# A ViT layer on one core: a reordered fill, an empty fifth tile slot, a last norm in two parts, early table loads, and split last stores

## The chip, the core and the metric

The kernel runs on one core of one Trainium2 chip. The metric is the device time of one execution in microseconds (us). The core has five engines, each with its own stream of instructions in a fixed order: PE (TensorE, matmuls), DVE (VectorE), ACT (ScalarE), POOL (GpSimd) and SP (SyncE, here only the issuing of DMAs). They meet at semaphores: `wait_ge(s, v)` stops an engine until a count has been reached, and everything behind that wait in its stream stops too.

## The reference, cut to what matters

Per image (64 images of 224 x 224 x 3, cut into 14 x 14 patches, so 196 tokens of 192 features), all in float32:

```python
h = patches(x) @ W_tok + b_tok                        # 196 x 768 @ 768 x 192
# attention: a circular roll of softmaxed head scores, and two projections
n = layernorm(h)
z = softmax_over_tokens(n @ W_A)                      # 12 heads
out[i] = sum_j z[(j - i) % 196] / 196 * (n @ W_V)[j]  # a circular correlation
h = h + out @ W_proj + b_proj
# soft mixture of 8 experts x 4 slots
Xn = l2norm(layernorm(h));  logits = Xn @ l2norm(slots) * scale
D = softmax(logits, over tokens);  C = softmax(logits, over slots)
Y = C @ expert_up(gelu(expert_down(D.T @ Xn)))
h = h + Y
```

## The kernel before

Images are handled in 16 quads of four. The correlation is done as products with cosine and sine tables. The work of a quad is spread over the steps of a software pipeline: in step s, PE does the attention of quad s, the mixture of quad s-1, the first products of quad s+1 (`forward`, `heads`, `turn_heads`, `head_tokens`), and up to seven tiles of the patch embedding for later quads. `HB` is the PSUM bank of the tiles.

A tile n is 64 x 2 tokens: DVE transposes its pixels (`turn(n)`, L714), PE multiplies it with `w_tok` (`embed(n)`, six products), DVE adds the bias and writes the rows (`rows(n)`, L726). There are 98 tiles, seven to a group of raw pixels. `x_raw` has two buffers of one group each, filled by `load_x` (on SP); the first tiles of group 2 have an extra buffer in the space of `h1_rows` (`x_lead`). The fill (before step 0) does the first `FILL = 14 + LEAD` tiles. Its loads are cut in `CHUNKS`: 0 and 1 are group 0, 2 and 3 are group 1, and 4 is the lead of group 2. `tiles_of_steps` deals the other tiles to the slots (s, t) of the steps in order, seven to a step, and skips those in `SKIP`. Slot t of a step is a fixed place in PE's stream: slot 4 stands between `project(s, 2)` and `heads(s+1)`, slot 5 before `head_tokens(s+1)`, slot 6 after `combine(s-1)`, at the end. When the tiles have run out, slots named in `WARM` are given six products whose result nobody reads (`keep_warm`).

Rows are moved from `h_rows` (64 tokens to a partition range) to `h` (a token order for the attention) by small DMAs, `move_h`, two for each half image and piece (L382); SP issues them, and ACT shares those of quad 0. The layer norm of quad k begins with `norm_stats(k, i)` on DVE (L735), which waits for the moves. All orders are written out by hand in the `step`, `first_step` and `last_step` function of each engine. After the attention, `residual(k, i)` (L804, L809) writes `h1` and its statistics, `unit_moments(k)` (DVE) makes variances, `roots(k)` (POOL, L475) takes the powers for a quad at once, `unit_scale(k)` (DVE, L825 to L830) makes the scales, and `unit(k, i)` (ACT, L590) applies them. The mixture follows: `turn_units`, `logits`, `turn_logits`, `dispatch_exp` (ACT, L604), `slot_inputs`, `expert_down`, `gelu` (ACT, L627), `expert_up`, `combine` (PE), `output(k, i)` (DVE, L873), and the store. ACT needs another function table for Exp than for Gelu, so each step has two table loads. Matmuls are all issued by one helper and have its line L1008 in the profile.

## Time and profile before

| | us |
|---|---|
| median of 3 runs (656.55 to 658.7) | 657.29 |
| the profiled execution, its own time | 657.77 |
| its span, first to last record | 656.0 |
| PE busy | 617.0 (94%) |
| DVE, ACT, POOL busy | 476.1, 356.4, 341.4 |

The profile is of one execution. Its times are from the start of the span. A matmul of float32 has several records, so that a tile's six products show as x12, and their ends are modelled: the start of the next instruction says when PE was really free. An engine's row ends with its idle time before it and who ended it, in brackets.

### The profile page before, as it was taken

The numbers are of one execution on the slowest core, as the hardware profiler recorded it, in microseconds if no ns is written. First come the engines' busy times: TensorE is split into PE (matmuls) and PEld (weight loads), VectorE is DVE, ScalarE is ACT, GpSimd is POOL, SyncE is SP. The second block draws the span as 40 slices with busy tenths as digits, with TensorE's granted clock in tenths as the row PEclk, the third lists the DMA queues.
The fourth block names the chain that finished last, engine by engine and source line by source line (L and its number), as shares of the span: only waits on it lengthen the run. The fifth ranks groups of instructions, "written<-read, shape, count | busy, mean of one in ns | idle before, by whom it ended". The sixth has DMA issues, their size and how long they took to land.

```text
span 656.0 us, 16762 instructions
## 1 busy us (share of the span) xinstructions
PE 617.0 (94%) x6232; PEld 574.3 (88%) x6232; DVE 476.1 (73%) x1389; ACT 356.4 (54%) x881; POOL 341.4 (52%) x363
## 2 busy tenths in 40 slices
PE   2958899999999999999999999999999999999983
PEld 2957889999999999999998999999998889999872
DVE  1543777788787879788787878878785969685732
ACT  0004245656565665655566565656566768586551
POOL 0015657456564546647454645656455767685410
PEclk9979999999999999999999999999999999999997
DMA  9981818081735537634638264453020212010011
GB/s 243 267 169 31 185 24 189 14 182 56 156 94 113 131 71 161 130 88 92 131 66 178 51 132 104 87 125 65 6 62 15 54 22 61 15 40 17 23 37 38
DMA packets 39250, 61.10 MB, mean 93 GB/s; under 512 B 4545, under 2 KB 36098, under 8 KB 36226
## 3 DMA queue, kind: packets, MB, share of 16 engines
q1 hardware_dynamic: 34608, 53.39, 37.5%
q10 hardware_dynamic: 4562, 6.64, 4.2%
q8 instruction: 50, 0.82, 0.6%
q14 instruction: 30, 0.25, 0.1%
HBM read 40.75 MB, written 9.63 MB: 77 GB/s over the span
## 4 chain that ended last, share of the span: by engine, by line
PE 76%; POOL 7%; DVE 6%; issue 4%; DMA 2%; ACT 2%; ACTq 1%; DVEq 0%; POOLq 0%
PE bank L1008 70%; PE bank L1139 3%; POOL mix_t_lo L470 2%; POOL sumdif L448 1%; DMA x_raw<-in_x 1%; POOL sumdif L449 1%; DMA h<-h_rows 1%; DVE h_rows L873 1%; DVE st L735 1%; POOL sm L440 1%; ACTq L382 1%; POOL u_spec L464 1%; DVE x_t L714 1%; PE bank L1060 1%; PE bank L1179 0%
## 5 line engine op out<-in xcount | busy, mean ns | idle before, releaser
L1008 PE MATMUL bank<-w_tok,x_t 128*128 128x192 f32 x1368 | 251.2, 335 | 20.1 <-DVE x_t L714 12.4
L1008 PEld LDWEIGHTS bank<-w_tok,x_t 128*128 128x128 f32 x1368 | 226.0, 194 | 28.2 <-DMA b_tok<-in_tok_b 12.4
L470 POOL TENSOR_TENSOR mix_t_lo<-mix,mix_t_hi 96x392 fp32r<-96x392 f32 x64 | 65.2, 1019 | 82.1 <-ACT mix_t_hi L581 82.0
L714 DVE STREAM_TRANSPOSE x_t<-x_raw 128x768 f32<-128x768 f32 x95 | 91.7, 967 | 16.6 <-DMA x_raw<-in_x 16.6
L464 POOL TENSOR_TENSOR u_spec<-v_own,v_cross 98x384 f32<-98x384 f32 x64 | 64.3, 1005 | 52.3 <-DVE v_cross L783 52.0
L475 POOL TENSOR_TENSOR sm<-sm,halves 98x16 f32<-98x16 f32 x16 | 46.6, 2912 | 68.4 <-DVE sm L820 68.4
L533 ACT ACTIVATE xln<-h,sm 98x192 f32<-98x192 f32 x128 | 62.6, 540 | 25.4 <-DVE sm L761 25.4
L590 ACT ACTIVATE xn<-h_rows,sm 98x192 f32<-98x192 f32 x128 | 61.3, 542 | 25.1 <-DVE sm L830 25.1
L1008 PE MATMUL bank<-w_p_hi,mix_t_hi 96*98 96x192 f32 (+1 forms) x256 | 70.1, 274 | 1.1 <-POOL mix_t_lo L470 0.7
L1008 PE MATMUL bank<-w_v_hi,spec_hi 96*98 96x192 f32 x256 | 67.7, 264 | 2.2 <-DVE v_cross L783 1.7
L726 DVE TENSOR_TENSOR h_rows<-bank,b_tok 128x192 f32<-128x192 f32 x98 | 33.6, 343 | 46.9 <-PE bank L1008 46.9
L1008 PE MATMUL bank<-w_p_hi,mix_t_lo 96*98 96x192 f32 x256 | 65.2, 255 | 0.0
L1008 PE MATMUL bank<-w_p_lo,mix_t_hi 96*98 96x192 f32 (+1 forms) x256 | 64.7, 253 | 0.0
L1008 PE MATMUL bank<-w_v_hi,spec_lo 96*98 96x192 f32 x256 | 64.6, 252 | 0.0
L1008 PE MATMUL bank<-w_v_lo,spec_hi 96*98 96x192 f32 x256 | 64.5, 252 | 0.0
L440 POOL TENSOR_TENSOR sm<-sm,neg_halves 98x8 f32<-98x8 f32 x16 | 26.4, 1648 | 72.9 <-DVE sm L756 72.9
L457 POOL TENSOR_TENSOR spec_lo<-spec,spec_hi 96x392 fp32r<-96x392 f32 x64 | 64.2, 1024 | 0.0
L804 DVE TENSOR_TENSOR h_rows<-bank,h 98x384 f32<-98x384 f32 x64 | 35.3, 551 | 34.3 <-PE bank L1008 34.3
L1008 PE MATMUL bank<-pack,u_spec 98*96 98x98 f32 x512 | 54.3, 248 | 0.0
L1008 PEld LDWEIGHTS bank<-w_p_hi,mix_t_hi 96*98 96x98 f32 (+1 forms) x256 | 42.1, 165 | 11.4 <-issue 8.0
L1008 PEld LDWEIGHTS bank<-pack,u_spec 98*96 98x96 f32 x512 | 50.1, 164 | 1.2 <-issue 1.2
L1008 PE MATMUL bank<-pack,sumdif 98*96 98x98 f32 x512 | 49.2, 248 | 1.1 <-POOL sumdif L449 1.1
(118 smaller groups left out, 1287.4 us busy)
## 6 DMA issues: line engine op xcount, KB each, us to landing
x_raw<-in_x SPq DMA_DIRECT2D x88, 336.0 KB, 8.0
out<-h_rows SPq DMA_DIRECT2D x64, 147.0 KB
h<-h_rows SPq DMA_DIRECT2D x224, 36.8 KB
x_raw<-in_x SPq DMA_DIRECT2D x12, 192.0 KB, 9.2
x_raw<-in_x ACTq DMA_DIRECT2D x12, 192.0 KB, 11.2
pack<-in_pack ACTq DMA_DIRECT2D x1, 1198.0 KB
x_raw<-in_x SPq DMA_DIRECT2D x8, 144.0 KB, 8.6
x_raw<-in_x ACTq DMA_DIRECT2D x8, 144.0 KB, 10.1
```

Source lines behind the costliest of these rows:

```text
L440: nc.gpsimd.tensor_tensor(sm[:, 1, :, :], sm[:, 3, :, :], neg_halves[0:HALF, :, :], ALU.pow).then_inc(s_rstd, 1)
L457: nc.gpsimd.tensor_tensor(lo[:, :, :], spec[i][:, :, :], hi[:, :, :].bitcast(F32), ALU.subtract).then_inc(s_spec_lo, 1)
L464: nc.gpsimd.tensor_tensor(u_spec[i % 2][:, :, :], v_own[i % 2][:, :, :], v_cross[i % 2][:, :, :], ALU.add).then_inc(s_u, 1)
L470: nc.gpsimd.tensor_tensor(lo[0:CH, :, :], mix[i % 2][:, :, :], hi[0:CH, :, :].bitcast(F32), ALU.subtract).then_inc(s_mix_lo, 1)
L475: nc.gpsimd.tensor_tensor(sm2[:, 5:7, :, :], sm2[:, 2:4, :, :], halves[0:HALF, :, :, :], ALU.pow).then_inc(s_root, 1)
L533: last = nc.scalar.activation(xln[i][:, c, :], h[k % 3][:, c, i, :], ACT.Identity, bias=sm[:, 4, c, i:i + 1], scale=sm[:, 1, c, i:i + 1])
L590: last = nc.scalar.activation(xn[:, i, c, :], h1[:, c, q * QI + i, :], ACT.Identity, bias=sm2[:, 4, c, i:i + 1], scale=sm2[:, 1, c, i:i + 1])
L714: nc.vector.transpose(x_t[n % XT][:, :, :, :].rearrange("p c u t -> p u c t"), src[:, :, :, at].rearrange("p u r (s x) -> p s u r x", s=2) ...
L726: nc.vector.tensor_tensor(h_rows[g % ROWBUFS][:, j, :], src[:, 0:DIM], b_tok[:, :], ALU.add).then_inc(s_rows, 1)
L804: nc.vector.tensor_tensor(h1[:, :, q * QI + i, :], J[0:HALF, 0:2 * DIM].rearrange("p (c d) -> p c d", c=2), h[k % 3][:, :, i, :], ALU.add) ...
L1008: return nc.tensor.matmul(dst, lhsT, rhs, start=start, stop=stop, **kw)
L1139: last = nc.tensor.transpose(F[i % 2][0:CH, at:at + HALF], xn[:, i, c, s * CH:(s + 1) * CH], ident[0:HALF, 0:HALF])
```

## The change

It has five parts. (1) The fill has one tile more (`LEAD` 4); the lead's chunk 4 is now fetched on SP alone, after the moves of quad 0; the constants on ACT's queue are cut into the tables needed first (388 of 2396 columns) and the rest, and the rest with `w_v` and `w_p` is issued after ACT's moves; each image of quad 0 has a semaphore of its own, and DVE's and PE's orders in the fill follow. (2) Slot 4 of steps 5 to 11 is empty, so tiles end in step 12 and not in step 11, and `WARM` loses slot 6 of steps 12 to 15, slot 0 of step 12, and slot 5 of step 11, which has a tile now. (3) For the last quad the moments, roots and scales are made for images 0 to 2 first (inside `residual(15, 2)` and `residual(15, 3)`), and for image 3 where they were. (4) ACT makes a small Exp after `gelu(14)` and a small Gelu after `dispatch_evac(15)`, whose results nobody reads. (5) The last quad's store is cut into pairs of images, half 0 on SP and half 1 on ACT.

```diff
-LEAD = 3
+LEAD = 4
-SKIP = set()
+SKIP = {(5, 4), (6, 4), (7, 4), (8, 4), (9, 4), (10, 4), (11, 4)}
...
+EARLY_TABLES = 128 + 2 * HALF + 64
...
+        def store_last(engine, c):
+            k = QUADS - 1
+            for pair in range(2):
+                engine.wait_ge(s_o, QI * k + 2 * pair + 2)
+                i = 2 * pair
+                at = k % 2 * QI + i
+                for s in range(2):
+                    engine.dma_start(out_v[k, c, s][:, i:i + 2, :],
+                                     h1[QTR * s:QTR * (s + 1), c, at:at + 2, :]).then_inc(s_out[k % 2], 16)
...
-            LOADS = {0: 4, 1: 5, 2: 6, 3: 7, 4: 8, 5: 9, 6: 10, 7: 11, 8: 12, 9: 13}
+            LOADS = {0: 4, 1: 5, 2: 6, 3: 7, 4: 8, 5: 9, 6: 10, 7: 11, 8: 12, 10: 13}
...
-            fetch_first(sp, 4, (0,))
             sp.wait_ge(s_rows, HT)
             move_h(sp, 0, 0, (0,))
-            load_x(sp, 2, (0,))
+            fetch_first(sp, 4, (0, 1))
+            load_x(sp, 2, range(SETS))
...
+            def roots_of(k, part, images):
+                pool.wait_ge(s_var2, k + part + 1)
+                nc.gpsimd.tensor_tensor(sm2[:, 5:7, :, images], sm2[:, 2:4, :, images], halves[0:HALF, :, :, images],
+                                        ALU.pow).then_inc(s_root, 1)
...
+                if (k, i) == (QUADS - 1, FIRST_PART):
+                    act.wait_ge(s_unit, k + 2)
...
+                if k == QUADS - 1:
+                    nc.scalar.activation(zh[:, 0:2 * QI], neg_halves[:, :, :].rearrange("p c b -> p (c b)"), ACT.Gelu)
...
+                if k == QUADS - 2:
+                    nc.scalar.activation(zh[:, 0:2 * QI], neg_halves[:, :, :].rearrange("p c b -> p (c b)"), ACT.Exp)
...
-            act.dma_start(block_sb[:, :], pack).then_inc(s_const, 16)
...
+            act.dma_start(block_sb[:, 0:EARLY_TABLES], pack[:, 0:EARLY_TABLES]).then_inc(s_tables, 16)
...
             move_h(act, 0, 0, (1,))
-            load_x(act, 2, (1,))
+            act.dma_start(w_v, w_v_in).then_inc(s_const, 16)
+            act.dma_start(w_p[0:CH], w_p_in[0:CH]).then_inc(s_const, 16)
+            act.dma_start(w_p[CH:], w_p_in[CH:]).then_inc(s_const, 16)
+            act.dma_start(block_sb[:, EARLY_TABLES:], pack[:, EARLY_TABLES:]).then_inc(s_const, 16)
...
             def norm_stats(k, i):
-                if i == 0:
+                if k == 0:
+                    dve.wait_ge(s_h_first[i], 64)
...
+                if (k, i) == (QUADS - 1, FIRST_PART - 1):
+                    moments_of(k, 0, slice(0, FIRST_PART))
+                if (k, i) == (QUADS - 1, QI - 1):
+                    scale_of(k, 0, slice(0, FIRST_PART))
...
-            WARM = {11: (5,), 12: (0, 5, 6), 13: (0, 5, 6), 14: (0, 5, 6), 15: (0, 5, 6)}
+            WARM = {12: (5,), 13: (0, 5), 14: (0, 5), 15: (0, 5)}
...
-                for t in range(6):
+                for t in range(8):
                     embed(n + t)
-                pe.wait_ge(s_const, N_CONST)
+                pe.wait_ge(s_tables, 16)
                 forward(0, 0)
-                embed(n + 6)
+                embed(n + 8)
                 forward(0, 1)
                 forward(0, 2)
-                embed(n + 7)
                 forward(0, 3)
-                embed(n + 8)
+                embed(n + 9)
                 heads(0)
                 turn_heads(0)
+                pe.wait_ge(s_const, N_CONST)
                 head_tokens(0)
-                embed(n + 9)
+                embed(n + 10)
```

The order of instructions at three places. First DVE in the fill, before the change, from the last moment of quad 0 (`sm`) to the splitting of the constants (`x_t` is a transposed tile, `h1_rows` the lead's pixels of chunk 4, `h_rows` the rows with their bias):

```order
L748 SCALAR_TENSOR_TENSOR sm<-sm 98x8
L756 SCALAR_TENSOR_TENSOR sm<-sm 98x8
L726 TENSOR_TENSOR h_rows1<-bank0,b_tok 128x192
L714 STREAM_TRANSPOSE x_t1<-x_raw1 128x4x6x32
L761 SCALAR_TENSOR_TENSOR sm<-sm 98x8
L726 TENSOR_TENSOR h_rows1<-bank3,b_tok 128x192
L714 STREAM_TRANSPOSE x_t2<-h1_rows 128x4x6x32
L878 CAST w_v_hi<-xn 96x384
L878 CAST w_p_hi<-xn 97x384
```

and after it:

```order
L783 SCALAR_TENSOR_TENSOR sm<-sm 98x8
L791 SCALAR_TENSOR_TENSOR sm<-sm 98x8
L759 TENSOR_TENSOR h_rows1<-bank3,b_tok 128x192
L747 STREAM_TRANSPOSE x_t2<-h1_rows 128x4x6x32
L796 SCALAR_TENSOR_TENSOR sm<-sm 98x8
L759 TENSOR_TENSOR h_rows1<-bank0,b_tok 128x192
L747 STREAM_TRANSPOSE x_t0<-h1_rows 128x4x6x32
L759 TENSOR_TENSOR h_rows1<-bank3,b_tok 128x192
L747 STREAM_TRANSPOSE x_t1<-h1_rows 128x4x6x32
L759 TENSOR_TENSOR h_rows2<-bank0,b_tok 128x192
L932 CAST w_v_hi<-xn 96x384
L932 CAST w_p_hi<-xn 97x384
```

The scales of quad 0 (L761, now L796) now stand behind the transpose of tile 14, the first that reads chunk 4; before, they stood ahead of it. The splitting of the constants stands two transposes later.

Second, PE in step 5 around slot 4 (`spec` are the spectra of the next quad, `mix_t` the mixed heads), before:

```order
L1008 MATMUL bank5<-w_p_hi,mix_t0_lo 98x192
L1008 MATMUL bank0<-w_tok,x_t2 128x192 x6
L1008 MATMUL bank1<-spec0,pack 32x196 x2
L1008 MATMUL bank1<-spec1,pack 32x196 x2
L1008 MATMUL bank1<-spec2,pack 32x196 x2
L1008 MATMUL bank1<-spec3,pack 32x196 x2
L1008 MATMUL bank5<-w_p_hi,mix_t1_hi 98x192
```

and after:

```order
L1064 MATMUL bank5<-w_p_hi,mix_t0_lo 98x192
L1064 MATMUL bank1<-spec0,pack 32x196 x2
L1064 MATMUL bank1<-spec1,pack 32x196 x2
L1064 MATMUL bank1<-spec2,pack 32x196 x2
L1064 MATMUL bank1<-spec3,pack 32x196 x2
L1064 MATMUL bank5<-w_p_hi,mix_t1_hi 98x192
```

The six products of the tile are gone from between the projection of image 2 and `heads`.

Third, DVE in step 15 from the last but one residual on (`st2`, `sm2`: statistics and moments of the second norm, `hid` the hidden values of quad 14), before:

```order
L804 TENSOR_TENSOR h1_rows<-bank5,h0 98x2x192
L809 BN_STATS st2<-h1_rows 98x6 x2
L863 TENSOR_SCALAR hid1<-hid,pack 128x32
L866 TENSOR_TENSOR hid_blk<-hid1,pack 128x128 x2
L804 TENSOR_TENSOR h1_rows<-bank5,h0 98x2x192
L809 BN_STATS st2<-h1_rows 98x6 x2
```

and after, from the last two of nine moment instructions on:

```order
L861 TENSOR_SCALAR sm2<-sm2 98x2x3
L862 TENSOR_SCALAR sm2<-sm2 98x2x3
L917 TENSOR_SCALAR hid1<-hid,pack 128x32
L920 TENSOR_TENSOR hid_blk<-hid1,pack 128x128 x2
L839 TENSOR_TENSOR h1_rows<-bank5,h0 98x2x192
L844 BN_STATS st2<-h1_rows 98x6 x2
L867 SCALAR_TENSOR_TENSOR sm2<-sm2 98x2x3
L870 RECIPROCAL sm2<-sm2 98x2x3
L872 SCALAR_TENSOR_TENSOR sm2<-sm2 98x2x3
```

Nine small moment instructions now stand ahead of the hidden blocks of quad 14, and three scale instructions behind the last residual.

## Rows read from the trace of the kernel before

**Rows 1.** The page: chain that ended last, by engine.

```profile
PE 76%; POOL 7%; DVE 6%; issue 4%; DMA 2%; ACT 2%; ACTq 1%; DVEq 0%; POOLq 0%
```

**Rows 2.** Timeline of PE, step 10: start, duration, line, out<-in, records.

```profile
437.49 0.38 PE L1073 MATMUL bank<-pack,z_n 128*98 128x128 f32 x2
...
464.46 2.13 PE L1008 MATMUL bank<-w_tok,x_t 128*128 128x192 f32 x12
...
472.93 2.22 PE L1008 MATMUL bank<-w_tok,x_t 128*128 128x192 f32 x12
474.98 0.38 PE L1073 MATMUL bank<-pack,z_n 128*98 128x128 f32 x2
```

**Rows 3.** Timeline of PE, steps 11 and 12.

```profile
497.78 0.84 PE L1008 MATMUL bank<-pack,u_spec 98*96 98x98 f32 x8
...
505.26 2.11 PE L1008 MATMUL bank<-w_tok,x_t 128*128 128x192 f32 x12
...
507.97 0.91 PE L1008 MATMUL bank<-y,c_t 32*98 32x192 f32 x16
509.59 0.42 PE L1073 MATMUL bank<-pack,z_n 128*98 128x128 f32 x2 [0.72 <-DVE z_n L772]
...
527.90 0.84 PE L1008 MATMUL bank<-pack,u_spec 98*96 98x98 f32 x8
```

**Rows 4.** Chain of waits, steps 12 and 13: start, duration, what.

```profile
515.26 1.01 POOL u_spec L464
...
545.35 1.01 POOL u_spec L464
```

**Rows 5.** Timeline of PE, the fill.

```profile
12.41 22.42 PE L1008 MATMUL bank<-w_tok,x_t 128*128 128x192 f32 x120 [12.41 <-DVE x_t L714]
...
43.93 6.44 PE L1008 MATMUL bank<-w_tok,x_t 128*128 128x192 f32 x24 [6.00 <-DVE h_rows L726]
51.50 0.89 PE L1008 MATMUL bank<-pack,sumdif 98*96 98x98 f32 x8 [1.13 <-POOL sumdif L449]
...
65.28 0.38 PE L1073 MATMUL bank<-pack,z_n 128*98 128x128 f32 x2
```

**Rows 6.** Timeline of DVE, the fill.

```profile
42.48 1.14 DVE L735 BATCH_NORM_STATS2 st<-h 98x6 f32<-98x192 f32 x4 [5.94 <-DMA h<-h_rows]
...
48.53 0.17 DVE L761 SCALAR_TENSOR_TENSOR sm<-sm 98x8 f32<-98x8 f32 x1 [0.68 <-POOL sm L440]
```

**Rows 7.** Timeline of SP, its DMA issues.

```profile
29.40 6.61 SPq L382 DMA_DIRECT2D h<-h_rows  x8
36.05 2.12 SPq L373 DMA_DIRECT2D x_raw<-in_x  x4
```

**Rows 8.** Windows of 2 us: busy by engine, PE's granted clock, DMA share, GB/s.

```profile
42.00:44.00 2.00, 0.07 (x1) 0.07 (x1) 1.52 (x6) 0.00 (x0) 0.00 (x0) 0.50 1.09 208
```

**Rows 9.** DMA view, 22 to 24 us, the constants moving (queue q10 is ACT's).

```profile
q10 hardware_dynamic: 66, 0.63, 90.5%
```

**Rows 10.** Timeline of DVE, step 0.

```profile
81.31 0.98 DVE L714 STREAM_TRANSPOSE x_t<-x_raw 128x768 f32<-128x768 f32 x1 [1.83 <-DMA x_raw<-in_x]
```

**Rows 11.** Chain of waits, the end.

```profile
627.93 1.47 DVE h_rows L873 x3
...
634.38 0.55 PE bank L1139 x4
...
636.81 1.28 ACT L604
...
641.97 1.28 ACT L627
...
644.56 0.94 PE bank L1008 x4
...
647.84 0.93 DVE h_rows L873 x2
```

**Rows 12.** Timeline of SP, stores of the last two quads.

```profile
630.40 20.72 SPq L401 DMA_DIRECT2D out<-h_rows  x8
```

More of the change, by code:

```diff
@@ L166, in moved @@
 def moved(quad):
-    return 32 * sum(len(PIECES[q][LAST[q]]) for q in range(quad + 1) if q % 3 == quad % 3)
+    return 32 * sum(len(PIECES[q][LAST[q]]) for q in range(1, quad + 1) if q % 3 == quad % 3)
 def moved_early(g):
@@ L282, in build @@
         s_h = [sem(f"s_hq{i}") for i in range(3)]
+        s_h_first = [sem(f"s_h_first{i}") for i in range(QI)]
+        s_tables = sem("s_tables")
         s_he = [sem(f"s_he{i}") for i in range(ROWBUFS)]
@@ L432, in _ @@
                 step(s)
-            for q in range(2):
-                sp.wait_ge(s_out[q], 64 * QUADS // 2)
+            sp.wait_ge(s_out[0], 64 * QUADS // 2)
+            sp.wait_ge(s_out[1], 64 * (QUADS // 2 + 1))
         @block.gpsimd
@@ L681, in _ @@
             act.dma_start(b_tok[:, :], tok_b.rearrange("(o e) -> o e", o=1).to_broadcast([128, DIM])).then_inc(s_embed, 16)
[L682 to L689 removed]
+            for chunk in range(1, 4):
+                fetch_first(act, chunk, (1,))
+            act.dma_start(block_sb[:, 0:EARLY_TABLES], pack[:, 0:EARLY_TABLES]).then_inc(s_tables, 16)
             act.wait_ge(s_pool, 1)
@@ L722, in rows @@
                         if LAST[quad] == g - ROWBUFS:
-                            dve.wait_ge(s_h[quad % 3], moved(quad))
+                            after(dve, s_h[quad % 3], moved(quad))
                     after(dve, s_he[g % ROWBUFS], moved_early(g - ROWBUFS))
@@ new lines, in residual, with moments_of @@
+                if (k, i) == (QUADS - 1, QI - 1):
+                    scale_of(k, 0, slice(0, FIRST_PART))
+            def moments_of(k, part, images):
+                own = 4 * (k + part)
+                stats, m = st2[:, :, images, :], sm2[:, :, :, images]
+                dve.wait_ge(s_vx, own + 1)
+                after(dve, s_xn, QI * k)
+                moments(stats, m, s_vx, own + 1)
+                nc.vector.tensor_tensor(m[:, 2, :, :], m[:, 2, :, :], m[:, 4, :, :], ALU.add).then_inc(s_vx, 1)
+                dve.wait_ge(s_vx, own + 4)
+                nc.vector.tensor_scalar(m[:, 3, :, :], m[:, 2, :, :], LN_EPS, None, ALU.add)
+                nc.vector.tensor_scalar(m[:, 2, :, :], m[:, 2, :, :], float(DIM), None, ALU.mult).then_inc(s_var2, 1)
@@ new lines, in scale_of @@
+            def scale_of(k, part, images):
+                m = sm2[:, :, :, images]
+                dve.wait_ge(s_root, k + part + 1)
+                nc.vector.scalar_tensor_tensor(m[:, 7, :, :], m[:, 6, :, :], L2_EPS, m[:, 5, :, :], ALU.mult,
+                                               ALU.add).then_inc(s_vs, 1)
+                dve.wait_ge(s_vs, 2 * (k + part) + 1)
+                nc.vector.reciprocal(m[:, 1, :, :], m[:, 7, :, :]).then_inc(s_vs, 1)
+                dve.wait_ge(s_vs, 2 * (k + part) + 2)
+                nc.vector.scalar_tensor_tensor(m[:, 4, :, :], m[:, 0, :, :], -1.0, m[:, 1, :, :],
+                                               ALU.mult, ALU.mult).then_inc(s_unit, 1)
@@ L986, in first_step @@
                 rows(n + 7)
+                dve.wait_ge(s_const, N_CONST)
+                split_high()
+                turn(n + 10)
                 rows(n + 8)
+                rows(n + 9)
                 head_max(0)
@@ L991, in first_step @@
                 square_slots()
-                rows(n + 9)
+                rows(n + 10)
                 scale_slots()
```

69 lines of the change are left out of this document (30 added, 39 removed).

## The prediction

> **What bounds the kernel now.** I read first the page's chain: PE has 76% of it [rows 1]. Then PE's timeline of a full step: step 10 runs from `turn_soft` at 437.49 to the next at 474.98, 37.49 us, with no idle entry between, and slot 4 alone keeps PE from 464.46 to `heads`, about 2.0 us [rows 2]. So in steps 1 to 10 what PE doesn't issue is saved, until another engine is late. Steps 12 to 14 are different: `u_spec` of image 0 comes at 515.26 and at 545.35, 30.1 us apart, with only three groups of unread products in each [rows 4]; there the loop over DVE, ACT and POOL sets the time. The fill waits for DMAs: PE stands 6.00 us before 43.93 behind DVE, and DVE stood 5.94 us for the moves of quad 0 [rows 5, 6]. At the end a single chain runs through all engines [rows 11].
>
> **The fill.** PE does ten tiles from 12.41 in 22.42 us [rows 5], 1.95 each once it runs. With chunk 3 no longer behind the constants and the statistics taken image by image, I expect tiles 7 to 13 without a long stand, so tile 13 ends near 42.7: (12.41 + 22.42 = 34.8, and four more of 1.95). But now chunk 4 decides. SP is in its moves until 29.40 + 6.61 = 36.0, and then issues eight loads at 2.12/4 = 0.53 each, to 40.3 [rows 7]. From 36 on these must arrive: `w_v`, `w_p` and the rest of the constants, 1.33 MB, and chunk 4, 1.57 MB (sizes from the shapes in the diff). The constants move fast, 0.63 MB in 2 us, and take nearly all of the queues' time when they do [rows 9]: 3.5 us. The pixels and weights (1.87 MB) moved at 208 GB/s at 42 [rows 8]: 9 us. So chunk 4 lands at 36.0 + 3.5 + 9 = 48.5. Bounds: 44 if the constants hide (36 + 7.5 for 1.57 MB at that rate), and 51 if all is slower by a quarter.
>
> Behind the landing: the transpose, 1.0 us, the scales, then ACT and POOL: from the scales at 48.53 to `forward(0, 0)` at 51.50 it was 3.0 [rows 5, 6]. That gives 52.5. PE meanwhile stands from 42.7 to about 50, and the clock falls: after the stand of 6 us it was granted 0.50 [rows 8], that is 1.2 GHz, and two tiles took until 50.37 (6.44 us, not 3.9) [rows 5]. Tile 14, now ahead of `forward`, would end near 54. From `forward(0, 0)` to `turn_soft(0)` it was 65.28 - 51.50 = 13.8 [rows 5], with four tiles between, now three: about 12. Step 0 so starts at 66.4 and not 65.28: **+1.1** (from -3 to +3.5). In return the fill has one tile more.
>
> Step 0 had a stand of 1.83 for the pixels of group 3 [rows 10]. That load starts after the moves of quad 1, whose rows are now done earlier against the step, but its first tile comes one slot sooner: **-0.8** (between -1.8 and 0).
>
> **Steps 5 to 12.** Step 11 of before has no tile in slots 4 and 6 and is the pattern for an empty slot 4. There `combine` starts at 507.97 and ends near 508.8, 33.8 us after 474.98; in step 10 slot 6 starts 472.93 - 437.49 = 35.4 after the step's start [rows 2, 3]. So the empty slot gave 1.6 of its 2.0: the rest went to a later `heads` chain. With tile 6 behind it (2.05), a step of six tiles takes 33.8 + 2.05 = 35.9. Six steps, 5 to 10: 6 x 1.6 = **-9.7**. Bounds: -12.3 if all 2.05 come, -5 if the loop of the other engines takes half. The tiles left out come back: in step 11 slot 6 is filled, and in step 12 slots 1 and 2. Before, from `inverse(11, 3)` at 497.78 to `inverse(12, 3)` at 527.90 it is 30.1 [rows 3]. After: 508.8 - 497.78 + 2.05 + 0.05 = 13.1 to `turn_soft(12)`, and then PE-bound as in step 11, 497.78 - 474.98 = 22.8 less one tile, 20.75. Sum 33.9: **+3.75**. This is a net -5.95, of which the spare tile in the fill makes its part. Loads and moves have time: rows of quad 14 end at slot 2 of step 12, and only four moves, 0.83 us each [rows 7], are behind them, for statistics in step 13.
>
> **Fewer unread products.** Slot 6 after `combine` is dropped in steps 12 to 15. Step 12 of before began without it and step 13 with it, and both have the same 30.1 to `u_spec` [rows 4]; DVE and POOL cover it. So nothing in steps 12 to 14; in step 15, where no next quad's statistics stand in DVE's stream, up to 1.3: **-0.7** (0 to -1.3). The clock: before step 12 PE had the same gap without slot 6, 0.72 us idle [rows 3], with no slow products after it. The Trainium skill ("TensorE: Matmul & The Clock Gate", Part 1) says that the gate halves the clock when PE has been idle; that speaks against taking out products that keep it busy, and it is the third rival below.
>
> **The last norm.** Before, `unit_scale(15)` stands behind three outputs at 627.93, and images 0 to 3 of `xn` follow one another until the last `turn_units` at 634.38 [rows 11]. After, images 0 to 2 are normed while PE is in `combine`; image 3 follows the outputs: 627.93 + 1.47 for three, 0.5 for its scales and 1.0 for `xn` give 631, 3.3 before 634.4. Against it stands a 1.2 us piece of moments ahead of the hidden blocks of quad 14, which delays `expert_up` by about 0.9, most of which PE gets back as its clock there rises sooner in the work. **-3.0** (0 if the blocks' delay cascades, -3.3).
>
> **The table loads.** They stood in the chain for 1.28 each, at 636.81 and 641.97 [rows 11]. Without the first, Exp waits for the maximum anyway (0.4), and PE's three unread products stand ahead of `turn_dispatch`: 0.5. Without the second, Gelu waits for `expert_down`, and the five unread products end shortly before `expert_up`: 0.6. Sum **-1.1** (-0.5 to -2.0). The Exp load after `gelu(14)` is hidden by ACT's wait for `expert_up`. The Trainium skill ("ScalarE: Activation LUTs", What ACT_TABLE_LOAD costs) counts 2.66 us for a switch with its drain, not 1.28; by it the two would give 2 x 1.38 = 2.8 more, and the time 641.7; I give that 1 in 100. The trace of before disagrees with it: in the chain `turn_dispatch` and `expert_up` follow without room for another 1.4 behind either load.
>
> **The last stores.** The last output starts at 647.84, and the span ends at 656.0; SP is issuing until 630.40 + 20.72 = 651.1 [rows 11, 12], so four issues take 2.3 and the rest 4.9. With two queues the last pair is two issues each, 1.1, and half as many bytes are behind each: **-2.3** (-1 to -3).
>
> **Sum.** +1.1 - 0.8 - 9.7 + 3.75 - 0.7 - 3.0 - 1.1 - 2.3 = -12.75. The profiled execution took 657.77, so 645.0; it lies 0.5 above the median of 657.29, which I take off: **644.5**.
>
> **The rivals.**
> 1. *Another engine takes over in steps 5 to 10.* The empty slot gives 0.8, not 1.6: 644.5 + 5 = 649.5. For it speaks that step 11 already kept 0.4 of the empty slot back, and had to wait 0.72 for `z_n` at its end [rows 3]; against it, that slot 6 fills that wait in the changed kernel. 14 in 100.
> 2. *Chunk 4 comes early*, near 44: no cold clock, step 0 at 61 to 62, so about 4.5 less: 640. It hangs on how two queues share. 15 in 100.
> 3. *The clock falls in steps 13 to 15* (the other side). PE would run at 1.2 GHz through a part of each step. A stand in the fill cost 2.5 us [rows 5]; to lose the whole sum it must cost over 4.3 in each of three steps, that is two tiles' worth twice over. With a loop that half the clock holds for most of a step, 8 per step, the time is 644.5 + 24 = 668.5. Only gaps of under a microsecond speak for it. 3 in 100.
> 4. *Chunk 4 comes very late*, past 52, or the constants do: 644.5 + 4.5 = 649. 7 in 100.
> 5. *The gains don't add*: the tail's pieces hide one another, and the time is 656, no change. 2 in 100.
> The forecast itself has 58 in 100 (and 1 for the page's price of a table load), with its own range from 642 to 647.
>
> **How the numbers follow.** The range takes in rivals 1, 2 and 4: 639 to 650.5. A measurement tells about 0.3%, 2 us, from no change. Faster 0.95: all but rivals 3 and 5. Same 0.02. Slower 0.03.
>
> **What would show it.** Right: `turn_soft` of steps 5 to 11 35.9 apart, and 37.5 before; a first wait of PE in the fill near 42 for a transpose of `h1_rows`, and step 0 at 64 to 68; no table load between 630 and the end but one that is hidden; `inverse(12, 3)` 33.9 behind `inverse(11, 3)`; 30.1 per step from there; a granted clock of 1.00 up to step 15. Wrong: PE idle for POOL or DVE in each of steps 5 to 10, or a clock of 0.50 after slot 5 of steps 12 to 15; or a fill that ends a tile's time or more from 66.4.

## The result, and the profile after

| | before | changed |
|---|---|---|
| median, us (5 runs each, same chip) | 657.85 | 653.63 |
| lowest to highest | 656.55 to 658.81 | 652.31 to 654.24 |
| profiled execution, its span | 657.77, 656.0 | 652.31, 650.5 |

The ratio is 0.9931, with a 95% interval of 0.9907 to 0.9955: faster by 0.7%, about 4.2 us. The forecast was 644.5, in a range from 639 to 650.5. The direction was right, the size a third of what was forecast, and the time lies outside the range.

The two profiles, cut at the places of the forecast's terms (a term is the difference of two stretches; M is the start of DVE's three outputs of quad 13, at 599.76 before and 597.64 after):

| stretch, and where its ends are read | forecast | measured |
|---|---|---|
| start to `turn_soft(0)`: 65.28, now 68.81 | +1.1 | +3.5 |
| step 0: 34.93, now 34.53 | -0.8 | -0.4 |
| steps 1 to 10: `turn_soft(11)` 474.98, now 468.95 | -9.7 | -9.2 |
| on to `inverse(12, 3)`: 527.90, now 525.74 | +3.75 | +3.9 |
| M to the start of the last `turn_units`: 34.61, now 33.56 | -3.7 | -1.05 |
| on to `combine(15)`: 11.52, now 10.32 | -1.1 | -1.2 |
| on to the end: 10.11, now 8.98 | -2.3 | -1.1 |
| sum | -12.75 | -5.5 |

At M the kernel is 2.1 us ahead, as at `inverse(12, 3)`: steps 13 to 15 gave and took nothing. Four terms hold within 0.5 us. The 7.2 us that are missing are in the fill (2.4), in the stretch from M to the last `turn_units` (2.65), in the stores (1.2), and 1.0 in small parts. The median is 9.1 above the forecast. The profiled times (652.31 against 645.0) hold 7.3 of that; the other 1.8 are the 0.5 that the forecast took off for the profiled execution of before, and 1.3 by which the profiled execution of the changed kernel lies under its median (mean granted clock 0.985, and 0.979 to 0.982 in the other four).

**Steps.** PE's timeline of the changed kernel, as in [rows 2, 3]:

```profile
433.00 0.38 PE L1129 MATMUL bank<-pack,z_n 128*98 128x128 f32 x2
...
468.95 0.38 PE L1129 MATMUL bank<-pack,z_n 128*98 128x128 f32 x2
...
491.75 0.84 PE L1064 MATMUL bank<-pack,u_spec 98*96 98x98 f32 x8
...
525.74 0.84 PE L1064 MATMUL bank<-pack,u_spec 98*96 98x98 f32 x8
```

Step 10 takes 35.95 us (forecast 35.9), and `inverse(11, 3)` at 491.75 is 33.99 ahead of `inverse(12, 3)` (forecast 33.9).

**Fill.** PE's timeline, as in [rows 5]; then DVE's, and SP's issue of chunk 4:

```profile
12.06 30.05 PE L1064 MATMUL bank<-w_tok,x_t 128*128 128x192 f32 x168 [12.06 <-DVE x_t L747]
51.56 4.21 PE L1064 MATMUL bank<-w_tok,x_t 128*128 128x192 f32 x12 [9.45 <-DVE h_rows L759]
55.56 1.51 PE L1064 MATMUL bank<-pack,sumdif 98*96 98x98 f32 x8
...
68.81 0.38 PE L1129 MATMUL bank<-pack,z_n 128*98 128x128 f32 x2
```

```profile
50.21 0.98 DVE L747 STREAM_TRANSPOSE x_t<-h_rows 128x768 f32<-128x768 f32 x1 [10.38 <-DMA h_rows<-in_x]
```

```profile
35.27 4.30 SPq L370 DMA_DIRECT2D h_rows<-in_x  x8
```

Windows of 2 us (PEclk stands third from the end), and the queues' shares from 42 to 44 us (queue: packets, MB, share of the 16 engines):

```profile
44.00:46.00 2.00, 0.00 (x0) 0.00 (x0) 0.00 (x0) 0.00 (x0) 0.00 (x0) 1.00 1.02 265
46.00:48.00 2.00, 0.00 (x0) 0.00 (x0) 0.00 (x0) 0.00 (x0) 0.00 (x0) 0.78 1.12 217
48.00:50.00 2.00, 0.00 (x0) 0.00 (x0) 0.00 (x0) 0.00 (x0) 0.00 (x0) 0.50 1.09 211
```

```profile
q10 hardware_dynamic: 69, 0.55, 83.4%
q1 hardware_dynamic: 66, 0.10, 16.9%
```

Fourteen tiles run without a long stand, as forecast. Then PE stands 9.45 us, DVE 10.38 for chunk 4, which lands at 50.2 and not at 48.5. While ACT's queue (q10) moves its constants, the queue of the pixels (q1) gets 0.10 MB in 2 us; from 46 on it is alone, at 211 to 217 GB/s. By 48 the granted clock is 0.50, so tile 14 takes 4.0 us where a tile takes 2.0, and `forward(0, 0)` waits behind it until 55.56.

**The end.** PE's timeline from `combine(14)` to the last `turn_units`, as in [rows 11], and the windows there:

```profile
624.13 0.91 PE L1064 MATMUL bank<-y,c_t 32*98 32x192 f32 x16
626.68 0.51 PE L1195 MATMUL bank<-pack,xn 98*96 98x98 f32 x4 [1.65 <-DVE h_rows L927]
627.03 0.55 PE L1064 MATMUL bank<-w_tok,x_t 128*128 128x192 f32 x2
627.62 0.86 PE L1195 MATMUL bank<-pack,xn 98*96 98x98 f32 x4
628.27 1.53 PE L1064 MATMUL bank<-w_tok,x_t 128*128 128x192 f32 x4
629.60 0.86 PE L1195 MATMUL bank<-pack,xn 98*96 98x98 f32 x4
630.26 1.11 PE L1064 MATMUL bank<-w_tok,x_t 128*128 128x192 f32 x4
631.20 0.50 PE L1195 MATMUL bank<-pack,xn 98*96 98x98 f32 x4
```

```profile
626.00:628.00 2.00, 1.28 (x9) 1.01 (x10) 1.41 (x6) 0.84 (x2) 0.01 (x1) 0.85 0.00 0
628.00:630.00 2.00, 2.00 (x10) 1.88 (x9) 0.00 (x0) 1.37 (x3) 0.00 (x0) 0.50 0.40 91
630.00:632.00 2.00, 2.00 (x13) 1.73 (x11) 0.00 (x0) 0.74 (x2) 0.00 (x0) 0.80 0.45 135
```

The first `turn_units` isn't released by ACT's `xn` (made from 623.62 on) but by `output(14, 2)`: it writes to an F bank (a PSUM bank that the outputs have to read first) and waits for `s_o`, the count of outputs. After it the clock falls to 0.50, and the unread products between the `turn_units` take 1.1 to 1.5 us and not 0.84 (their time in the kernel with slot 6, below).

**The stores.** DVE's last outputs, then the queues of SP and ACT:

```profile
642.45 1.95 DVE L927 TENSOR_TENSOR h_rows<-bank,h_rows 98x384 f32<-98x384 f32 x4 [2.48 <-PE bank L1064]
```

```profile
643.50 2.32 SPq L399 DMA_DIRECT2D out<-h_rows  x4
```

```profile
643.50 2.39 ACTq L399 DMA_DIRECT2D out<-h_rows  x4
```

Before, four issues of SP for this quad ended at 651.1 [rows 12], 4.9 us before the end; now each of two queues has four, and from the last issue's end (645.9) to the end it is 4.6.

### The profile page after: what moved, and what is told of

Its sections match the earlier page's. It is cut to its first block, busy times and chain, and to the rows that moved or that the text cites. A ratio compares the mean times of both kernels' runs of the same rounds, so it can differ in the third digit from the quotient of the medians.

```text
span 650.5 us, 16640 instructions
## 1 busy us (share of the span) xinstructions
PE 607.2 (93%) x6160; PEld 563.2 (87%) x6160; DVE 479.1 (74%) x1401; ACT 355.3 (55%) x883; POOL 341.4 (52%) x364
## 4 chain that ended last, share of the span: by engine, by line
PE 67%; POOL 9%; issue 9%; DVE 7%; DMA 3%; ACT 2%; SPq 2%; ACTq 0%; DVEq 0%; POOLq 0%
PE bank L1064 62%; POOL mix_t_lo L488 4%; PE bank L1195 3%; POOL sumdif L466 2%; DMA h_rows<-in_x 2%; POOL sumdif L467 2%; DVE h_rows L927 1%; DMA x_raw<-in_x 1%; ACT xln L558 1%; SPq L388 1%; POOL u_spec L482 1%; POOL sm L458 1%; DVE st L770 1%; DVE x_t L747 1%; SPq L370 1%
## 5 line engine op out<-in xcount | busy, mean ns | idle before, releaser
L1064 PE MATMUL bank<-w_tok,x_t 128*128 128x192 f32 x1296 | 237.8, 335 | 22.4 <-DVE x_t L747 12.1
L1064 PEld LDWEIGHTS bank<-w_tok,x_t 128*128 128x128 f32 x1296 | 214.1, 194 | 30.1 <-DMA b_tok<-in_tok_b 12.0
L493 POOL TENSOR_TENSOR sm<-sm,halves 98x16 f32<-98x16 f32 (+2 forms) x17 | 47.0, 2764 | 56.8 <-DVE sm L862 56.8
L458 POOL TENSOR_TENSOR sm<-sm,neg_halves 98x8 f32<-98x8 f32 x16 | 26.4, 1648 | 66.9 <-DVE sm L791 66.9
L1064 PEld LDWEIGHTS bank<-pack,u_spec 98*96 98x96 f32 x512 | 50.2, 164 | 0.9 <-issue 0.9
```

The costliest lines, as they stand in the source:

```text
L458: nc.gpsimd.tensor_tensor(sm[:, 1, :, :], sm[:, 3, :, :], neg_halves[0:HALF, :, :], ALU.pow).then_inc(s_rstd, 1)
L493: nc.gpsimd.tensor_tensor(sm2[:, 5:7, :, images], sm2[:, 2:4, :, images], halves[0:HALF, :, :, images], ALU.pow).then_inc(s_root, 1)
L1064: return nc.tensor.matmul(dst, lhsT, rhs, start=start, stop=stop, **kw)
```

## The experiments

In the tables below, O is the start of DVE's three outputs of quad 14, and "low clock" the stretches between M and the last `turn_units` where a 2 us window shows less than 1.00. Ratios are to the kernel before, on the same chip.

### The fill

The old fill in the changed kernel (fill code of every engine and `LEAD` as before, all else changed):

> The changed kernel with the fill of before (17 tiles, chunk 4 ahead of the moves on both queues, constants whole). Theory, the new fill waits for chunk 4: the first turn_soft is back at 65.3, not 68.8; steps of six tiles stay at 35.9; step 12 has one tile more (+2.05). In all 1.5 us faster than the changed kernel, span about 649. Rival, the new fill is a gain with its spare tile: span 652 or more.

Chunk 4 ahead of everything else:

```diff
             fetch_first(sp, 3, (0,))
+            fetch_first(sp, 4, (0,))
             sp.wait_ge(s_rows, HT)
             move_h(sp, 0, 0, (0,))
-            fetch_first(sp, 4, (0, 1))
...
             act.dma_start(block_sb[:, 0:EARLY_TABLES], pack[:, 0:EARLY_TABLES]).then_inc(s_tables, 16)
+            fetch_first(act, 4, (1,))
```

> The changed kernel with chunk 4 fetched on both queues right behind chunk 3, ahead of the moves of quad 0; the constants stay behind the moves. Theory, only the place of chunk 4 makes the fill late: DVE doesn't wait for it, PE has no stand of 9 us and no fall of the clock, the first turn_soft comes at 58 to 61, and the kernel is 7 to 10 us faster than the changed one. Rival, the DMA engines are the bound and the moves wait behind chunk 4 as they did before: DVE waits for the moves until 40 or later, and the first turn_soft is at 65 or later.

Half of chunk 4 on ACT's queue behind its moves and ahead of the constants:

```diff
-            fetch_first(sp, 4, (0, 1))
+            fetch_first(sp, 4, (0,))
...
             move_h(act, 0, 0, (1,))
+            fetch_first(act, 4, (1,))
```

> The changed kernel with half of chunk 4 on ACT, behind its moves and ahead of the constants. Theory, in the changed kernel chunk 4 waits because the constants on the other queue take the engines' time: chunk 4 lands at 43.5 to 45.5 (not 50.2), the first turn_soft at 61 to 64. If the constants are then late for DVE's splitting, that shows as a wait of DVE for w_v, 1 to 2 us. Rival, the volume or SP's issue time sets it: landing 48 or later, 67 or more.

The empty slot 4 alone, on the kernel before (`SKIP`, `LOADS` and `WARM` of the change):

> The kernel before with the empty slot 4, its loads and its unread products alone (17 tiles in the fill). Theory: steps 5 to 10 take 35.9, not 37.5 (-9.2), step 11 +1.3, step 12 with four tiles +4.5, so -3.4 in all, and the end of the kernel unchanged. Rival, the gain is in the end and not in the slots: within 1 of before.

| kernel | median, us | ratio (95%) | `turn_soft(0)` |
|---|---|---|---|
| changed | 653.63 | 0.9931 (0.9907 to 0.9955) | 68.81 |
| old fill | 651.98 | 0.9916 (0.9884 to 0.9949) | 69.12 |
| chunk 4 first | 641.81 | 0.9744 (0.9708 to 0.9779) | 57.63 |
| chunk 4 split | 649.79 | 0.9872 (0.9836 to 0.9908) | 63.01 |
| slots alone | 655.79 | 0.9961 (0.9931 to 0.999) | 67.07 |

PE's timeline with chunk 4 first, and DVE's wait:

```profile
12.18 27.98 PE L1065 MATMUL bank<-w_tok,x_t 128*128 128x192 f32 x156 [12.18 <-DVE x_t L748]
41.13 4.21 PE L1065 MATMUL bank<-w_tok,x_t 128*128 128x192 f32 x24 [0.97 <-DVE h_rows L760]
...
57.63 0.38 PE L1130 MATMUL bank<-pack,z_n 128*98 128x128 f32 x2
```

```profile
39.27 0.62 DVE L771 BATCH_NORM_STATS2 st<-h 98x6 f32<-98x192 f32 x2 [1.22 <-DMA h<-h_rows]
```

With the split, DVE's wait for chunk 4, and with the old fill DVE's wait for the moves:

```profile
45.76 0.98 DVE L748 STREAM_TRANSPOSE x_t<-h_rows 128x768 f32<-128x768 f32 x1 [5.15 <-DMA h_rows<-in_x]
```

```profile
46.33 1.14 DVE L769 BATCH_NORM_STATS2 st<-h 98x6 f32<-98x192 f32 x4 [9.02 <-DMA h<-h_rows]
```

The order of the DMAs is the cause. Chunk 4 ahead of the moves and constants removes DVE's stand of 10.4 us; two tiles take 4.07 us, at the full clock, and step 0 starts 11.2 us earlier; half of chunk 4 ahead of the constants removes half. Both edits also give half of the chunk to ACT's queue, and what that gives by itself was not tried. The order alone is not enough either: the old fill has chunk 4 on both queues ahead of the moves, but the constants ahead of the moves too, and DVE waits 5.94 us or more for the moves, against 1.22 here.

The old fill is not settled by one profile: the same code waits 5.94 us for the moves in [rows 6], 8.23 with the slots alone and 9.02 here, and `turn_soft(0)` comes at 65.28, 67.07 and 69.12. So a part of the +3.5 is that the profiled execution of before was an early one, and the medians (653.63 and 651.98, on two chips, with intervals that overlap) don't tell the two fills apart. The new fill stands in nine of the profiles here, with `turn_soft(0)` from 67.33 to 69.34, so it starts step 0 no earlier than the old one; for that its spare tile makes step 12 shorter (32.67 us, against 34.61 with the old fill). Together it gives nothing that these runs show, and with chunk 4 first 12 us.

The slots alone give steps of 35.93 us and a ratio of 0.9961: from `turn_soft(1)` to `inverse(12, 3)` they are 3.4 us shorter than before, as expected (the 5.3 of the changed kernel has the spare tile in it), of which a later fill, a step 0 longer by 1.0 and a low clock at the end took a part in this profile.

### The end

Four edits on the changed kernel. The A banks for the last quad, which nothing else uses by then (`logits(15)` waits for the outputs instead):

```diff
-                    after(pe, s_o, (k - 1) * QI + 3 + i)
+                    if k == QUADS - 1:
+                        pe.wait_ge(s_coef, QUADS)
+                    else:
+                        after(pe, s_o, (k - 1) * QI + 3 + i)
...
-                        last = nc.tensor.transpose(F[i % 2][0:CH, at:at + HALF], xn[:, i, c, s * CH:(s + 1) * CH],
+                        last = nc.tensor.transpose((A if k == QUADS - 1 else F)[i % 2][0:CH, at:at + HALF], xn[:, i, c, s * CH:(s + 1) * CH],
```

> The changed kernel with one difference: turn_units of quad 15 is written to the two A banks, which nothing else uses any more at that point, and so doesn't wait for output(14, 2) and output(14, 3) to have read the F banks' other users; logits(15) waits for them in its place. What is measured is the stretch from the start of DVE's three outputs of step 15 (597.64 in the changed kernel) to the last turn_units (631.20), which is 33.56 there. Theory 1 (the gain of the split norm is lost at the wait for the F banks: turn_units(15, 0) starts at 626.68 although its xn was there at about 624.1): the first turn_units starts about 2 us earlier, at once after combine(14), and the last about 1 us earlier, bounded by the norm of image 3, whose xn comes at 628.90; total 0.5 to 1.5 us less than the changed kernel on its chip. Theory 2 (the last image's norm alone sets the end, whatever comes before): first turn_units earlier, the last one within 0.3 us of where it is, total unchanged. Theory 3 (the lower granted clock and the unread products between the four turn_units set it): the last turn_units moves by less than 0.5 us, the products just move earlier.

No unread products between the last four `turn_units` (all of `keep_warm(1)`, `(2)`, `(2)`, `(1)` there removed):

> The changed kernel without the six unread products that stand between its last four turn_units (keep_warm(1), (2), (2), (1)). Theory 1 (wait for the F banks, then one turn_units after another, the last waiting for image 3's xn at 628.90 and its bank): the stretch from the start of DVE's outputs of step 15 to the last turn_units, 33.56 in the changed kernel, becomes 1 to 2 us shorter, and the total by as much. Theory 3 (these products, at a granted clock of 0.50 and 1.11 us a pair, are what spaces the turn_units): the spaces of 0.94, 1.98 and 1.60 us between the four turn_units fall to what ACT's copy of a bank takes, and the last one comes 1.5 to 2.2 us earlier; but the clock behind it, in logits(15) and slot_inputs(15), may then stay at 0.50 for longer, which costs up to 1 us again. Against both: if they fill only waits that are there anyway, nothing moves by more than 0.3 us.

The group of slot 6 back in step 15:

```diff
-            WARM = {12: (5,), 13: (0, 5), 14: (0, 5), 15: (0, 5)}
+            WARM = {12: (5,), 13: (0, 5), 14: (0, 5), 15: (0, 5, 6)}
```

> The changed kernel with the unread product group of slot 6 put back in step 15 alone (four matmuls, 0.51 to 0.7 us). In the changed kernel the granted clock falls at 628 (0.50 in 628 to 630, 0.80 in 630 to 632). Theory A (the group that was taken out of step 15 is why the clock falls there): with it the clock stays at 1.00 or near it through 626 to 632, the last turn_units comes 0.5 to 1.5 us earlier, and the total is 0 to 1 us less than that of the changed kernel. Theory B (the clock falls for what PE does in the last six us, whose waits for xn leave it idle): the clock falls at the same place after the outputs, and the kernel is 0 to 0.7 us longer, the price of the group.

The last norm in one part (all of part 3 of the change undone):

> The changed kernel with the norm of quad 15 in one part again, for all four images at once; fill, slots, table loads and stores as changed. Measured by the stretch from the start of DVE's outputs of step 15 to the last turn_units: 33.56 in the changed kernel, 33.83 or so before less the 1.1 us of the table loads. Forecast of the prediction on record: the split is worth 3.0 us, so this kernel is 3 us longer than the changed one. Theory from the two traces: the split gives only 0.3 us, since turn_units(15, 0) waits for output(14, 2) either way, so this kernel is 0 to 0.6 us longer. A third way: with one part, DVE does its outputs of quad 14 earlier by the 1.5 us or so of the first part's norm, which stands ahead of them in the changed kernel, and the one part is as fast or faster: 0 to 1 us shorter.

Then combinations: A banks and slot 6; these two with chunk 4 first; one part and slot 6.

> The changed kernel with both of the two edits that shortened the tail by themselves: the last turn_units in the A banks, and the unread group of slot 6 back in step 15. Measured by the stretch from the start of DVE's three outputs of quad 14 (O) to the last turn_units: 6.46 before, 6.15 in the changed kernel (clock down to 0.50), 4.69 with the group alone, 3.03 with the A banks alone. Theory 1 (the wait for the F banks keeps 1.7 us of what the split norm can give): the stretch is about 3.0 to 3.5 us, and the kernel is 1 to 2 us shorter than the one with the group alone (0.9898 of before) if the stretch ahead of O is the same. Theory 2 (3.03 was only so short since O came 1.3 us late in that execution): 4.2 to 4.7 us, no further gain.

> The version that should beat all others: chunk 4 fetched on both queues right behind chunk 3, the last turn_units in the A banks, and the group of slot 6 back in step 15. If the causes add: 641.81 of the kernel with the early chunk, less 1.5 to 3 us of the tail (stretch from O to the last turn_units 4.61 there, 3.0 to 3.5 here): 639 to 640.5, a ratio of 0.970 to 0.973. If the clock falls ahead of O whatever is done in the tail (29.5 us from the outputs of quad 13 to O with the early chunk, 27.4 in the changed kernel), 638 to 641 depending on that.

> The changed kernel with the last norm in one part and the group of slot 6 back in step 15, to price the split at a full clock: stretch from O to the last turn_units 6.46 before (one part, clock 1.00), 4.69 with the split and the group. Theory 1 (the split is worth 1.5 to 1.8 us as long as the wait for the F banks stands): 6.2 to 6.5 us and a total 1.5 to 1.8 us above the kernel with the split and the group (0.9898 of before, so about 0.9925). Theory 2 (what the split gives is a matter of the clock alone): within 0.4 us of 4.69.

| kernel | ratio (95%) | M to O | O to last `turn_units` | sum | low clock |
|---|---|---|---|---|---|
| before | | 28.15 | 6.46 | 34.61 | 622 to 626 |
| changed | 0.9931 (0.9907 to 0.9955) | 27.41 | 6.15 | 33.56 | 626 to 632 |
| A banks | 0.9871 (0.9852 to 0.9890) | 28.68 | 3.03 | 31.71 | 600 to 604 |
| no products | 0.9934 (0.9907 to 0.9961) | 29.81 | 4.88 | 34.69 | 618 to 626, 628 on |
| slot 6 | 0.9898 (0.9876 to 0.9920) | 27.35 | 4.69 | 32.04 | none |
| one part | 0.9907 (0.9887 to 0.9927) | 27.67 | 7.69 | 35.36 | 616 to 622, 628 on |
| A banks, slot 6 | 0.9906 (0.9885 to 0.9927) | 30.39 | 4.68 | 35.07 | 618 to 628 |
| the same, chunk 4 first | 0.9748 (0.9732 to 0.9764) | 29.07 | 4.69 | 33.76 | 608 to 614 |
| one part, slot 6 | 0.9908 (0.9888 to 0.9927) | 26.40 | 6.72 | 33.12 | none |

First and last `turn_units` of three of them, from PE's timelines: with the A banks,

```profile
626.36 0.54 PE L1198 MATMUL bank<-pack,xn 98*96 98x98 f32 x4
...
629.48 0.54 PE L1198 MATMUL bank<-pack,xn 98*96 98x98 f32 x4
```

with slot 6,

```profile
624.30 2.22 PE L1064 MATMUL bank<-w_tok,x_t 128*128 128x192 f32 x12
626.35 0.50 PE L1195 MATMUL bank<-pack,xn 98*96 98x98 f32 x4
...
629.07 0.50 PE L1195 MATMUL bank<-pack,xn 98*96 98x98 f32 x4
```

and with one part and slot 6:

```profile
626.72 0.54 PE L1179 MATMUL bank<-pack,xn 98*96 98x98 f32 x4 [1.20 <-ACT xn L611]
...
630.11 0.54 PE L1179 MATMUL bank<-pack,xn 98*96 98x98 f32 x4
```

What the reader is to see: two kernels have no low clock at all in this stretch, and differ only in the split. The split costs 0.95 us ahead of O (its first moments stand on DVE ahead of the hidden blocks) and gives 2.03 behind it: 1.1 in all, not 3.0. That is one profile of each; the times of the two (0.9898 and 0.9908), and those of the changed kernel and the one in one part, don't tell them apart. With the wait for the F banks, O to the last `turn_units` is 6.15 at a low clock and 4.61 at a full one (chunk 4 first, below); with the A banks it is 3.03: so the wait held 1.6 us there. In the sum the A banks are only 0.3 under the kernel with slot 6 (31.71 and 32.04): its clock was low from 600 to 604, and O came 1.3 later. Put slot 6's group beside the A banks and the gain is gone (4.68), since the group fills PE until 2 us after O, where the wait had been:

```profile
626.86 2.22 PE L1064 MATMUL bank<-w_tok,x_t 128*128 128x192 f32 x12
628.91 0.50 PE L1198 MATMUL bank<-pack,xn 98*96 98x98 f32 x4
```

So these two with chunk 4 first are no faster than chunk 4 first alone (0.9748, against 0.9744 and 0.9771), where 0.970 to 0.973 was expected. Without the products between the `turn_units` the stretch behind O is 1.3 shorter (4.88 for 6.15), but the clock stays at 0.50 from 630 to 638, and `combine(15)` comes 13.2 us after the last `turn_units`, not 10.3: the time is the same.

When does the clock fall? Ahead of O no edit here decides it: with A banks and slot 6 it fell from 618 on, and with slot 6 alone, whose instructions are the same up to there, it didn't. Behind O the 18 profiles of this document fall into two groups. In ten, PE stood 1.65 us or more before the first `turn_units`, and in eight of them the clock fell to 0.50 between O and the last `turn_units`. In the other eight it stood 1.35 us or less, or not at all, and in none did it fall there. All five with the group of slot 6 in step 15 are among these eight. So that group, or the stand that it fills, very likely matters; two of the ten show that the stand alone doesn't decide.

The last stores as before, all on SP (the expectation speaks of eight issues; four of them belong to the last quad):

> The changed kernel with its last stores as before: all eight issued by SP in four pairs of quad-wide transfers once the last output is written, instead of by pairs of images on the queues of SP and ACT. (Of the eight rows of SP that the trace of before counts, four are the last quad's.) Measured from the start of the last output by DVE to the end of the span: about 8.2 us before, 7.0 in the changed kernel. Forecast on record: 2.3 us longer than the changed kernel. Theory from the two traces: 1.1 us longer, since each queue still issues four at 0.58 us and only the first pair of them starts 1 us earlier, and the time from the last issue to the end, 4.7 to 4.9 us, stays.

Its last outputs start at 646.03 and its span ends at 655.2, 9.2 us, as before the change (646.81 to 656.0; 9.1 with the slots alone); in the changed kernel it is 8.0, and 7.8 to 8.4 in the 14 other profiles with its stores. Median 654.79, ratio 0.9937 (0.9909 to 0.9965), not to be told from the changed kernel's. By the profiles the new stores are worth 1.1 us.

### What was left open, and a better version

> The kernel with chunk 4 fetched on both queues right behind chunk 3, once more, as the measure for the next two on this chip: 641.8 us as before within 0.5, a ratio of 0.974 to 0.976; turn_soft(0) at 56.5 to 58.

Chunk 4 first and A banks, without slot 6, and the first part's moments behind the hidden blocks:

```diff
-                if (k, i) == (QUADS - 1, FIRST_PART - 1):
-                    moments_of(k, 0, slice(0, FIRST_PART))
...
                 on(hidden_blocks, s - 1)
+                if s == QUADS - 1:
+                    moments_of(s, 0, slice(0, FIRST_PART))
```

> The kernel with the early chunk, the last turn_units in the A banks (no group in slot 6), and DVE's moments of the first three images moved from ahead of hidden_blocks(14) to behind it. Theory (two obstacles held the split norm back): M to O is 26.4 us at a full clock instead of 27.4, and O to the last turn_units 3.0 to 3.5 instead of 4.61, if the first part's norm is ready by then; together 1.5 to 2.5 us less than the repeated kernel, 639.3 to 640.3. Against it: with the moments 1 us later the xn of image 0 comes 1 us later, and takes back what the A banks give; then 0 to 1 us less. If the clock is at 0.50 somewhere between M and O, the first part is hidden by the slow products, and only the banks' 1.1 to 1.6 us show.

The changed kernel without the two small activations of part 4:

> The changed kernel without its two early activations, so that the tables are loaded where they are needed, as before. Stretch from the start of the last turn_units to that of combine(15): 11.52 us before, 10.32 in the changed kernel. On record: 1.1 us for both loads. Theory: 11.4 to 11.6 us, and the kernel 1.1 us longer than the changed one, ratio about 0.995. Against it, by the Trainium skill's page on ScalarE: two table switches would be worth more than the two loads of 1.28 us that the trace shows; then 11.9 us or more.

The version with A banks and the new order, and three unread products in slot 4 of step 15:

> The kernel of d1_banks_order with three unread products more (six matmuls, 1.1 us at a full clock) between project(15, 2) and project(15, 3), where PE is busy only 1.26 and 0.88 of 2 us. Theory 1 (the clock falls some us later because PE waits there): the granted clock stays at 1.00 from M to O, M to O is 26.4 to 27.4 us, and the kernel is 1 to 2.5 us shorter than d1 where d1's clock falls. Theory 2 (the fall has to do with something else, such as the idle stretch in the outputs before, or what the chip is doing): it falls in d3 as often as in d1, and the kernel is 0 to 1 us longer for the added products.

| kernel | median, us | ratio (95%) | M to O | O to last `turn_units` | low clock |
|---|---|---|---|---|---|
| chunk 4 first, again | 642.29 | 0.9771 (0.9745 to 0.9798) | 29.39 | 4.61 | 606 to 616 |
| A banks, new order | 638.65 | 0.9720 (0.9697 to 0.9743) | 27.84 | 3.23 | none |
| with slot 4's products | 638.48 | 0.9712 (0.9688 to 0.9735) | 27.86 | 3.25 | none |
| tables late | 654.06 | 0.9943 (0.9924 to 0.9962) | 27.40 | 6.12 | 626 to 632 |

Tables late, PE's timeline, the last `turn_units` and `combine(15)`:

```profile
631.11 0.50 PE L1189 MATMUL bank<-pack,xn 98*96 98x98 f32 x4
...
642.58 0.91 PE L1058 MATMUL bank<-y,c_t 32*98 32x192 f32 x16
```

That is 11.47 us, against 10.32: the two loads are worth 1.15. The Trainium skill ("ScalarE: Activation LUTs", What ACT_TABLE_LOAD costs) counts 2.66 us for a switch with its drain. By that price the prediction's working would have given 1.1 + 2.8 = 3.9 us for the two, an estimate, and no more than the 1.15 shows. ACT's timeline of the changed kernel shows no drain on either side of a load, only 0.02 us or less:

```profile
619.01 0.44 ACT L657 ACTIVATE hid<-bank,pack 128x16 f32<-128x16 f32 x2
619.47 1.28 ACT L662 ACT_TABLE_LOAD   x1
620.77 0.21 ACT L662 ACTIVATE zh<-neg_halves 128x8 f32<-128x8 f32 x1
```

With the A banks and the new order, DVE's timeline and PE's:

```profile
614.62 0.17 DVE L866 SCALAR_TENSOR_TENSOR sm<-sm 98x6 f32<-98x6 f32 x1 [1.28 <-POOL sm L493]
...
616.45 1.48 DVE L926 TENSOR_TENSOR h_rows<-bank,h_rows 98x384 f32<-98x384 f32 x3
```

```profile
616.28 0.54 PE L1199 MATMUL bank<-pack,xn 98*96 98x98 f32 x4 [1.35 <-ACT xn L617]
...
619.68 0.54 PE L1199 MATMUL bank<-pack,xn 98*96 98x98 f32 x4
```

M to O is not 26.4 but 27.84: `combine` starts at 614.03, but the outputs now stand behind the scales, which wait 1.28 us for POOL's powers. The wait moved; the sum, 31.07, is still the shortest of all, and the time 3.6 us below the repeated kernel on the same chip, more than the 1.5 to 2.5 expected. At a full clock the two edits are worth 1.0 in the sum (31.07, against 32.04 with F banks and slot 6); the repeated kernel also had a low clock from 606 to 616, ahead of O, which made its M to O 2.0 longer than the changed kernel's, and why these two versions had none is not shown. The added products of slot 4 cost nothing and changed nothing there, since between M and the last `turn_units` the clock fell in neither.

It did fall earlier in the version with the new order, in steps 13 and 14, which the table doesn't show:

```profile
530.00:532.00 2.00, 2.00 (x7) 2.00 (x7) 2.00 (x7) 1.65 (x6) 0.29 (x1) 0.50 0.00 0
562.00:564.00 2.00, 2.00 (x8) 2.00 (x7) 2.00 (x7) 2.00 (x7) 0.40 (x1) 0.53 0.13 32
```

These two steps took 30.78 and 30.79 us, not 30.1. The same fall came in step 13 of the A banks with slot 6 and chunk 4 first (30.77), and in none of the 15 other profiles without slot 6 in those steps. The best version takes 19 us (2.8 to 2.9%) less than the kernel before on its chip, and some 15 less than the changed one.

## Why the prediction was wrong, by its own steps

- **What bounds the kernel, and the steps.** Right. The empty slot gave 1.53 of its 2.0 us per step (forecast 1.6), the tiles brought back cost 3.9 (3.75), and no other engine took over: rival 1 falls. Step 0 gave 0.4 for 0.8, inside its range. Steps 13 and 14 keep 30.11 and a clock of 1.00 without slot 6. Rival 3 is not empty, though: in two later kernels the clock fell in these steps, at 0.7 us a step and not the 8 that the rival reckoned.
- **The fill, mis-sized: +3.5 for +1.1.** "So chunk 4 lands at 48.5" was 1.7 us too early. The pixels' rate was as forecast (211 to 217 GB/s for 208) once the constants were through, at 46; which part of the sum before that was short, no run shows. "Tile 14 would end near 54" was right for the clock but not for its start: it ran from 51.56 to 55.56, so `forward(0, 0)` came 1.6 later than that. The other 0.8 of the 2.4 lie behind it: from `forward(0, 0)` to `turn_soft(0)` it took 13.25 us and not "about 12", with a granted clock of 0.50 to 56 and 0.66 to 58; the same stretch took 12.4 with chunk 4 first and with the split, at a full clock or nearly so. Rival 2 (640) named the state that chunk 4 first then brought about: 641.8 us.
- **The last norm, the step that failed: "images 0 to 2 are normed while PE is in `combine`; image 3 follows the outputs"**. It priced `xn` and left out that `turn_units` writes to banks that `output` must read first, a wait in the code of `turn_units` itself (L1187 to L1191). At a full clock the split is worth 1.1 us with that wait (33.12 to 32.04 from M on); without it, and with the moments behind the hidden blocks, 1.0 more (31.07). The cost of the moments ahead of the hidden blocks, put at 0.9 "most of which PE gets back", was 0.95 and not given back.
- **Slot 6 of step 15, wrong in sign where it shows.** -0.7 was forecast. At a full clock dropping the group gives 0.1 (O to the last `turn_units` 4.61 for 4.69). With the group back the stretch from M was 1.5 us shorter (32.04 for 33.56), its clock never low. The sign of being wrong that the prediction named, a clock of 0.50 after slot 5 of step 15, is there at 628; between O and the last `turn_units` it came in eight of the 13 profiles without the group and in none of the five with it. The times of the two kernels have overlapping intervals, so a loss of up to 1.5 us by dropping the group is likely but not shown.
- **The table loads** were right: -1.1 forecast, -1.2 in the two profiles and -1.15 by their own run.
- **The last stores, mis-sized: -1.1 for -2.3.** "The last pair is two issues each, 1.1": both queues issue the first pair first, with 0.58 us an issue, and that pair can start only when output 1 is written, 1 us before output 3. The four issues of each queue end 1.5 us after the last output; one queue's four ended 2.4 after it before.
- **The range** left out a cause that runs through the whole end: the granted clock fell between M and the last `turn_units` in 14 of the 18 profiles, at different places, and moves the end by 1 to 3 us. What decides when it falls ahead of O is open; the same instructions ran with and without it.

## What to carry to other kernels

A load that decides when the pipeline starts belongs at the head of its queues, ahead of anything that is needed later: here two issue lines moved were worth 12 us, more than the whole change. When a result is made ready earlier, look at every wait of its consumer, the wait for the place it writes to above all, and at what the new instructions stand ahead of. Near the end, where PE has idle stretches, compare variants by stretches of equal granted clock, since the clock moves them by more than a small edit does.
